# Scan stage of a four-layer kernel: centring through TensorE's matrix, the residual added in PSUM, delta as row tiles, nine GpSimd pairs

## The chip, the cores and the metric

One Trainium2 chip, one core. The metric is device microseconds of one launch: 3828.71 us, the median of three runs (3825.76 to 3829.42). The engines are named as in the profile: PE is TensorE, DVE VectorE, ACT ScalarE, POOL GpSimd, SP SyncE, which issues the DMAs here.

## What is computed

Four layers over images of 96 channels. Only layer 0 is touched: two Mamba blocks over 4 images of 64 x 64 = 4096 positions, followed in the same program by a pooled branch, a depthwise convolution block, and two attention and feed-forward pairs.

```python
mu = seq.mean(-1); var = ((seq - mu) ** 2).mean(-1)
h = (seq - mu) * rsqrt(var + EPS) * ln_g + ln_b
xs, z = split(h @ in_w)                     # 192 channels each
xc = silu(causal conv over 4 taps of xs + conv_b)
dt, B, C = split(xc @ xproj_w)              # 6, 16 and 16 wide
delta = softplus(dt @ dt_w + dt_b)
dA = exp(delta * A);  dBx = delta * B * xc  # per channel and each of 16 states
h_t = dA_t * h_(t-1) + dBx_t                # the scan along the sequence
y = (sum over states of h_t * C) + Dp * xc
seq = seq + (y * silu(z)) @ out_w
```

## The kernel before, in words

`mamba_stage` (lines 142 to 908) runs the two blocks. Channels lie on partitions and positions on the free axis. Two images are worked on as a pair; their 2 x 192 inner channels fill `TILES` = 3 tiles of 128: tile 0 and 1 hold 128 channels of image 0 and 1, tile 2 the remaining 64 of each. The sequence is cut into chunks of N = 512 positions, so there are 2 layers x 2 pairs x 8 chunks = 32 steps (`STEPS`). Each step has `UNITS` = 48 units, one for each tile and state: one scan of 128 x 512.

Every engine's program is written by hand as a loop over the units u = 0 to 47. Engines meet only through semaphores, and each engine works strictly in the order of its program; the numbers in conditions such as `if u == 4` are those positions. In unit u:

- **PE** broadcasts one row of B to 128 partitions for unit u + 2 (`broadcast_b`, L506, bf16), into one of four PSUM slots `m_b_ps` (`B_RING` = 4), which the scan four units before must have left. `sums` (L492, and L485 for the skip term) adds the products of C and h into `m_y_ps` by the identity, 12 units behind (`LAG`).
- **ACT** makes the decay exp(delta * A) (`decay`, L677) four units ahead, and carries the last column of each four scans over (L684).
- **DVE** multiplies the broadcast B by delta * xc (`inflow`, L793) and scans (`scan`, L808).
- **POOL** multiplies two units' states by C at a time (L905).

For units in `POOL_PAIRS` (ten pairs of units before) POOL makes the product of B instead (L874), from B rows which a DMA has broadcast from `bc_rows`; no broadcast on PE and no product on DVE is made for these, and ACT puts their decay into the PSUM slot. The products go into one of `SLOTS` = 5 buffers.

Between these units lies the **front** of the next chunk (`front_step` of each engine): the mean on PE (L404, an all-1/96 matrix), centring on DVE (L724), squares on ACT (L553), the variance on PE (L409), 1/sqrt on ACT (L558, L562), normalising on DVE (L728), scale and shift on ACT (L576), the z projection on PE (L416, L421), the four taps of x (L432, L435), SiLUs on ACT (L588, L593), B, C and dt (L442), splitting B into three bf16 parts (L598 to L610, L735, L859), delta (L450, then L617, L622, L627, L740) and delta * xc on POOL (L862). And the **tail** of the chunk before: the last sums, the gate product (L772), the output projection in two matmuls per image (L518, L519) and the residual added on DVE (L782); then SP stores `m_xr` and loads the next.

PSUM is full: `front` has three banks, shared by all steps of the front and, in bank 2, by the output projection; `m_b_ps` has four and `m_y_ps` one. A step of the front may only overwrite a bank once its last reader is done, which is what `delta_ready`, `z_copied` and `out_added` are for.

PE's order in one unit is: broadcast, tail, sums, front. DVE's is: product of unit u, scan of unit u - 1, tail, gate, front. The front's positions on PE before are mean 0, var 4, z 9, 9 and 20, the taps in `X_AT`, B and C 28 to 30, delta 34 and 35; the tail's output projections 16 and 18.

Of the kernel before, what the change touches and what calls it, by code (L numbers as in the profile page):

```python
# [29 lines left out]
EPS = 1e-5  # L30
EXP_LN = "natural_log_exp_and_others"
# [14 lines left out]
POOL_PAIRS = (3, 5, 7, 9, 11, 13, 17, 19, 21, 23)  # L46
# [43 lines left out]
def pack_mamba(w):  # L90
# [15 lines left out]
    for img in range(2):  # L106
        lo, hi = img * REST, (img + 1) * REST
        factor = slice(img * RANK, (img + 1) * RANK)
        a["dt_w"][:, factor, img] = w["dt_w"][:, :, 0:P]
        a["dt_w"][:, factor, 2, lo:hi] = w["dt_w"][:, :, P:INNER]  # L110
        a["dt_w"][:, 2 * RANK, img] = w["dt_b"][:, 0:P]
        a["dt_w"][:, 2 * RANK, 2, lo:hi] = w["dt_b"][:, P:INNER]
# [34 lines left out]
def mamba_stage(nc, take, g, seq, bc_rows, conv_weights, band_dram):  # L147

    ctx = ExitStack()
    with ctx:  # L150
# [23 lines left out]
        def front_part(name):  # L174
# [5 lines left out]
        dt_w = front_part("dt_w")[0:2 * RANK + 1, :].rearrange("r (t m) -> r t m", m=P)  # L180
# [14 lines left out]
        dts = sb("m_dts", [2 * RANK + 1, N])  # L195
# [26 lines left out]
         skip_ready, y_gated, proj_ready, out_added,  # L222
# [8 lines left out]
             "skip_ready y_gated proj_ready out_added "  # L231
# [24 lines left out]
        def _(sp):  # L256
# [140 lines left out]
        def _(pe):  # L397
            mm = nc.tensor.matmul

            def mean(a, j):  # L400
# [44 lines left out]
            def project_delta(a, t):  # L445
# [4 lines left out]
                mm(front[:, t, :], dt_w[:, t, :], dts[:], start=True, stop=True).then_inc(delta_pre, 1)  # L450

            X_AT = ((11, 12, 13, 13), (16, 19, 19, 21), (23, 24, 27, 27))

            def front_step(u, a, par, done, fresh):


                for j in range(2):
                    if u == (0, 0)[j]: mean(a, j)
                    if u == (4, 4)[j]: var(a, j)
                for t in range(TILES):  # L460
                    if u == (9, 9, 20)[t]:
# [5 lines left out]
                    if u == (28, 29, 30)[t]: project_bc(a, par, t)  # L467
                    if u == (34, 35, 35)[t]: project_delta(a, t)
# [39 lines left out]
            def tail(it, par, before, u, fronts):  # L508
# [39 lines left out]
        def _(act):  # L548
            fn = nc.scalar.activation

            def square(a):
                act.wait_ge(centered, BEGUN + a + 1)
                fn(sq[:], xm[:], ACT.Square).then_inc(squared, 1)  # L553
# [41 lines left out]
            def top_part(a, par):  # L595
# [5 lines left out]
                fn(dts[0:2 * RANK, :], front[2 * STATE_ROWS:X_OUT, 0, :], ACT.Copy).then_inc(dt_copied, 1)  # L601
# [1400 lines left out]
```

## Time and profile before

| | |
|---|---|
| median of three runs | 3828.71 us |
| the profiled execution | 3845.27 us |
| its span, first to last instruction | 3843.5 us |
| scan stage, about | the first 2912 us of the span |
| one chunk in the steady part | 88.75 us |
| mean granted TensorE clock | 0.93 |

The profile is of one execution. Busy shares are time with an instruction at work, over the span; a matmul's end is modelled. In the rows below, a time in square brackets is how long the engine was idle before that instruction, and what ended it; `x4` means four instructions merged. One fp32 matmul of this kernel is two instructions. Line numbers are those of the kernel before.

### The profile page before, as it was taken

Reading aid. Unit: us, or ns where it says so; the run is one execution under the profiler, and the core shown is the slowest. Engines: PE = TensorE matmul, PEld = TensorE weight load, DVE = VectorE, ACT = ScalarE, POOL = GpSimd, SP = SyncE. Lnnn points to the kernel's source line nnn. Section 1 sums busy time; section 2 is a strip of 40 time slices with the busy share of each in tenths; the row PEclk is TensorE's granted clock in tenths of the full one; section 3 lists DMA queues with packets and bytes.
Section 4 is the critical chain, followed back from the end, with each engine's and each line's share of the span. In section 5 each row is a group of like instructions: output and inputs, shape, how many; then the busy total and the mean of one; then the engine's idle time right before and its main releaser. Section 6 shows DMA issues by size and latency. Waiting matters only on the chain. (4 is left out here: it accounts for less than half of the span.)

```text
span 3843.5 us, 47806 instructions
## 1 busy us (share of the span) xinstructions
PE 3307.7 (86%) x11093; PEld 1438.0 (37%) x11093; DVE 3110.5 (81%) x4521; ACT 2219.0 (58%) x3542; POOL 3045.7 (79%) x1670
## 2 busy tenths in 40 slices
PE   6999999998998998999999899899984579977776
PEld 1333333333333333333333333333331243446665
DVE  3888999999999999999999999999995412229995
ACT  4555666665566555566666556655551408856676
POOL 3998999999999999999999999999993000039995
PEclk8999999999999999999999999999997789989998
DMA  4666677777677676667777767666676782330001
GB/s 141 206 200 212 210 216 217 218 218 226 209 221 218 215 224 200 209 212 217 216 219 219 225 209 221 219 214 216 202 220 144 178 200 68 86 102 2 2 26 42
DMA packets 246228, 693.61 MB, mean 180 GB/s; under 512 B 120598, under 2 KB 121688, under 8 KB 194424
## 3 DMA queue, kind: packets, MB, share of 16 engines
q1 hardware_dynamic: 219864, 684.82, 59.1%
q10 hardware_dynamic: 26112, 6.30, 0.7%
q14 instruction: 199, 1.63, 0.1%
q8 instruction: 53, 0.87, 0.1%
HBM read 648.73 MB, written 42.29 MB: 180 GB/s over the span
## 5 line engine op out<-in xcount | busy, mean ns | idle before, releaser
L905 POOL TENSOR_TENSOR m_c_sb<-m_hs,m_c_sb 128x1024 f32<-128x1024 f32 x768 | 1794.0, 2352 | 118.3 <-DVE m_hs L808 73.7
L492 PE MATMUL m_y_ps<-m_c_sb,m_ident 128*128 128x512 f32 x3072 | 1572.7, 619 | 0.0
L808 DVE TENSOR_TENSOR_SCAN m_hs<-m_da,m_carry,m_b_ps 128x512 f32<-128x512 f32 x896 | 1112.3, 1264 | 0.0
L492 PEld LDWEIGHTS m_y_ps<-m_c_sb,m_ident 128*128 128x128 f32 x3072 | 591.3, 198 | 709.7 <-issue 630.2
L808 DVE TENSOR_TENSOR_SCAN m_hs<-m_b_ps,m_carry,m_inflow 128x512 f32<-128x512 f32 x640 | 808.3, 1263 | 0.0
L874 POOL TENSOR_TENSOR m_inflow<-m_du,m_inflow 128x1024 f32<-128x1024 f32 x320 | 753.7, 2355 | 20.3 <-DMA m_inflow<-bc_rows 18.9
L677 ACT ACTIVATE m_b_ps<-m_delta,m_scan_w 128x512 f32<-128x512 f32 x640 | 437.3, 686 | 573.3 <-DVE m_hs L808 573.3
L793 DVE TENSOR_TENSOR m_b_ps<-m_du,m_b_ps 128x512 f32<-128x512 f32 x896 | 608.6, 679 | 150.2 <-PE m_b_ps L506 145.4
L677 ACT ACTIVATE m_da<-m_delta,m_scan_w 128x512 f32<-128x512 f32 x896 | 619.2, 708 | 1.4 <-DVE m_delta L740 0.2
L1888 POOL TENSOR_SCALAR t_hn<-t_tok,t_mv,t_r 128x96 f32<-128x96 f32 x256 | 181.3, 718 | 518.7 <-ACT t_r L1720 518.6
L506 PE MATMUL m_b_ps<-m_b_parts,m_sel 96*128 96x512 bf16 x896 | 354.0, 396 | 188.8 <-DVE m_hs L808 181.7
L506 PEld LDWEIGHTS m_b_ps<-m_b_parts,m_sel 96*128 96x128 bf16 x896 | 89.2, 100 | 547.8 <-DVE m_hs L808 346.9
L432 PE MATMUL m_front<-m_hh,m_x_taps 96*128 96x512 f32 x512 | 246.0, 603 | 1.5 <-ACT m_zr L583 1.5
L553 ACT ACTIVATE m_sq<-m_xm 96x1024 f32<-96x1024 f32 x32 | 33.8, 1057 | 329.6 <-DVE m_xm L724 329.6
L583 ACT ACTIVATE m_zr<-m_front 128x1024 f32<-128x1024 f32 x64 | 51.9, 810 | 172.4 <-PE m_front L421 162.6
L432 PEld LDWEIGHTS m_front<-m_hh,m_x_taps 96*128 96x128 f32 x512 | 98.6, 193 | 129.6 <-issue 128.4
L862 POOL TENSOR_TENSOR m_du<-m_delta,m_xc 128x512 f32<-128x512 f32 x96 | 121.4, 1265 | 30.5 <-DVE m_delta L740 30.5
L416 PE MATMUL m_front<-m_hh,m_front_w 96*128 96x512 f32 x128 | 69.7, 669 | 80.8 <-ACT m_hh L576 80.8
L1811 DVE TENSOR_SCALAR t_a<-t_y,t_b 128x512 f16<-128x512 f16 x192 | 116.6, 660 | 19.4 <-ACT t_y L1754 19.2
L1181 PE MATMUL c_wide_ps<-c_pair_rows,c_band 64*64 64x252 f32 (+3 forms) x1344 | 84.0, 412 | 54.6 <-DMA c_pair_rows<-x_dram 38.6
L435 PE MATMUL m_front<-m_hh,m_x_taps 96*64 96x512 f32 x512 | 130.6, 611 | 0.0
L485 PE MATMUL m_y_ps<-m_xc,m_skip_d 128*128 128x512 f32 x192 | 128.6, 758 | 2.3 <-DVE m_gate L772 2.3
(179 smaller groups left out, 3985.3 us busy)
## 6 DMA issues: line engine op xcount, KB each, us to landing
m_c_sb<-bc_rows SPq DMA_DIRECT2D x256, 1024.0 KB, 4.7
m_c_sb<-bc_rows SPq DMA_DIRECT2D x256, 512.0 KB, 6.3
m_inflow<-bc_rows SPq DMA_DIRECT2D x192, 512.0 KB, 5.7
m_inflow<-bc_rows SPq DMA_DIRECT2D x256, 256.0 KB, 7.2
seq<-m_xr SPq DMA_DIRECT2D x32, 384.0 KB, 8.4
c_band<-band_dram SPq DMA_DIRECT2D x96, 112.0 KB, 3.7
m_xa<-in_x SPq DMA_DIRECT2D x16, 384.0 KB, 6.3
m_xr<-in_x SPq DMA_DIRECT2D x16, 384.0 KB, 5.5
```

The costliest lines, as they stand in the source:

```text
L432: last = mm(front[:, t, :], x_taps[:, k, 0:P], hh[:, t, k:k + N], start=(k == 0), stop=(k == TAPS - 1))
L435: last = mm(front[j * REST:(j + 1) * REST, 2, :], x_taps[:, k, P:INNER], hh[:, j, k:k + N], start=(k == 0), stop=(k == TAPS - 1))
L485: mm(y_ps[:], skip_d[:, t, :], xc[par][:, t, :], start=True, stop=False)
L492: last = mm(y_ps[:], ident[:], c_sb[:, QUAD * (q % C_RING) + slot, :], start=False, stop=(s == QUADS_T - 1 and slot == QUAD - 1))
L506: mm(b_ps[:, u % B_RING, :], chooser(t, s), b_parts[par][:], start=True, stop=True).then_inc(b_ready, 1)
L677: fn(to, delta[par][:, t, :], ACT.Exp, scale=a_neg[:, layer, u:u + 1]).then_inc(da_ready, 1)
L793: tt(slot, du[par][:, u // STATES, :], slot, ALU.mult).then_inc(dbx_ready, 1)
L808: nc.vector.tensor_tensor_scan(hs[:, u % RING, :], factor, inflow_of, carry[:, u:u + 1], ALU.mult, ALU.add).then_inc(h_ready, 1)
L862: nc.gpsimd.tensor_tensor(du[par][:, t, :], delta[par][:, t, :], xc[par][:, t, :], ALU.mult).then_inc(du_ready, 1)
L874: nc.gpsimd.tensor_tensor(inflow_sb[:, slot, :, :], du[par][:, t, :].rearrange("p (o n) -> p o n", o=1).broadcast_to([P, 2, N]), inflow_sb ...
L905: nc.gpsimd.tensor_tensor(c_sb[:, slot + i:slot + i + 2, :], hs[:, u % RING:u % RING + 2, :], c_sb[:, slot + i:slot + i + 2, :], ALU.mult) ...
L1888: last = nc.gpsimd.tensor_scalar(hn[:, k % HN_RING, i, 0:CH], tiles[:, i, :], mv[:, slot, i, 0:1], r[:, slot, i:i + 1], ALU.subtract, ALU. ...
```

## The change

1. **Centring.** The matrix of the first matmul becomes identity minus 1/96 (`centre_w`), so that PE delivers x minus its mean in PSUM. DVE's subtraction goes. ACT squares from PSUM and then copies the centred values to `m_xm`; var waits for that copy.
2. **Residual.** A matmul of `m_xr` by the identity opens the accumulation of the output projection (units 12 and 18), the two projection matmuls add to it (units 16 and 20), and ACT copies the sum back to `m_xr` (`take_xr`, units 17 and 20). DVE's two additions go.
3. **Delta.** ACT copies the 12 rows of dt three times, to partitions 0, 32 and 64 (`ROW` = 32), and each of the three matmuls reads its own 13 rows.
4. **Pairs.** `POOL_PAIRS` has nine pairs, (2, 4, 6, 9, 11, 13, 17, 20, 22), instead of (3, 5, 7, 9, 11, 13, 17, 19, 21, 23).
5. **Positions.** On PE var goes 4 to 3, the third z 20 to 22, some taps move, B and C to 28, 28, 29, delta to 34 for all three. On ACT 1/sqrt goes from 5 and 6 to 4 and 5, the halo from 4 to 7, the copies of z from 10 and 20 to 8 and 22, the splitting of B from 32 and 34 to 30 and 32, abs from 36 to 35. On DVE normalising goes from 8 to 7, the residual of B from 34 to 32, the second delta sum from 42 to 46.

```diff
-POOL_PAIRS = (3, 5, 7, 9, 11, 13, 17, 19, 21, 23)
+POOL_PAIRS = (2, 4, 6, 9, 11, 13, 17, 20, 22)
...
-        dts = sb("m_dts", [2 * RANK + 1, N])
+        dts = sb("m_dts", [TILES * ROW, N])
...
             def load_xa(it, l, pair, c):
-                sp.wait_ge(centered, BEGUN + it)
+                sp.wait_ge(mean_ready, BEGUN + 2 * it)
...
-                mm(front[0:CH, j, :], mean_w[:], xa[:, j, :], start=True, stop=True).then_inc(mean_ready, 1)
+                mm(front[0:CH, j, :], centre_w[:], xa[:, j, :], start=True, stop=True).then_inc(mean_ready, 1)
...
                     pe.wait_ge(squared, BEGUN + a + 1)
+                    pe.wait_ge(centered, BEGUN + a + 1)
...
-                mm(front[:, t, :], dt_w[:, t, :], dts[:], start=True, stop=True).then_inc(delta_pre, 1)
-
-            X_AT = ((11, 12, 13, 13), (16, 19, 19, 21), (23, 24, 27, 27))
+                rows = slice(t * ROW, t * ROW + 2 * RANK + 1)
+                mm(front[:, t, :], dt_w[rows, t, :], dts[rows, :], start=True, stop=True).then_inc(delta_pre, 1)
+
+            X_AT = ((11, 12, 13, 16), (16, 19, 19, 22), (23, 23, 27, 27))
...
-                    if u == (4, 4)[j]: var(a, j)
+                    if u == (3, 3)[j]: var(a, j)
...
-                    if u == (9, 9, 20)[t]:
+                    if u == (9, 9, 22)[t]:
...
-                    if u == (28, 29, 30)[t]: project_bc(a, par, t)
-                    if u == (34, 35, 35)[t]: project_delta(a, t)
+                    if u == (28, 28, 29)[t]: project_bc(a, par, t)
+                    if u == 34: project_delta(a, t)
...
-                    if u == (16, 18)[j]:
+                    if u == (12, 18)[j]:
                         pe.wait_ge(delta_ready, BEGUN + TILES * fronts)
+                        pe.wait_ge(xr_in, BEGUN + 16 * (it + 1))
+                        pe.wait_ge(out_added, BEGUN + 2 * it + j)
+                        mm(front[0:CH, 2, :], ident[0:CH, 0:CH], xr[:, j, :], start=True, stop=False)
+                    if u == (16, 20)[j]:
                         pe.wait_ge(y_gated, BEGUN + TILES * (it + 1))
-                        pe.wait_ge(out_added, BEGUN + 2 * it + j)
-                        mm(front[0:CH, 2, :], out_w[:, before, 0, :], gate[par][:, j, :], start=True, stop=False)
+                        mm(front[0:CH, 2, :], out_w[:, before, 0, :], gate[par][:, j, :], start=False, stop=False)
...
             def square(a):
-                act.wait_ge(centered, BEGUN + a + 1)
-                fn(sq[:], xm[:], ACT.Square).then_inc(squared, 1)
+                act.wait_ge(mean_ready, BEGUN + 2 * (a + 1))
+                fn(sq[:], front[0:CH, 0:2, :], ACT.Square).then_inc(squared, 1)
+                act.wait_ge(normed, BEGUN + a)
+                fn(xm[:], front[0:CH, 0:2, :], ACT.Copy).then_inc(centered, 1)
...
-                fn(dts[0:2 * RANK, :], front[2 * STATE_ROWS:X_OUT, 0, :], ACT.Copy).then_inc(dt_copied, 1)
+                for t in range(TILES):
+                    last = fn(dts[t * ROW:t * ROW + 2 * RANK, :], front[2 * STATE_ROWS:X_OUT, 0, :], ACT.Copy)
+                last.then_inc(dt_copied, 1)
...
+            def take_xr(it, j):
+                act.wait_ge(proj_ready, BEGUN + 2 * it + j + 1)
+                fn(xr[:, j, :], front[0:CH, 2, :], ACT.Copy).then_inc(out_added, 1)
+
+            def tail(it, u):
+                for j in range(2):
+                    if u == (17, 20)[j]: take_xr(it, j)
...
-            def centre(a):
-                dve.wait_ge(mean_ready, BEGUN + 2 * (a + 1))
-                tt(xm[:], xa[:], front[0:CH, 0:2, :], ALU.subtract).then_inc(centered, 1)
...
-                if u == 2: centre(a)
-                if u == 8: normalise(a)
-                if u == 34: residual1(a, par)
+                if u == 7: normalise(a)
+                if u == 32: residual1(a, par)
                 for t in range(TILES):
-                    if u == (42, 42, 47)[t]: softplus_sum(a, par, t)
+                    if u == (42, 46, 47)[t]: softplus_sum(a, par, t)
...
-                for j in range(2):
-                    if u == (17, 21)[j]:
-                        dve.wait_ge(proj_ready, BEGUN + 2 * it + j + 1)
-                        dve.wait_ge(xr_in, BEGUN + 16 * (it + 1))
-                        tt(xr[:, j, :], xr[:, j, :], front[0:CH, 2, :], ALU.add).then_inc(out_added, 1)
...
+            tt(centre_w[:], ident[0:CH, 0:CH], mean_w[:], ALU.subtract).then_inc(centre_ready, 1)
```

## Rows read from the trace of the kernel before

**Rows 1.** The page, busy time and share of the span of each engine.

```profile
PE 3307.7 (86%) x11093; PEld 1438.0 (37%) x11093; DVE 3110.5 (81%) x4521; ACT 2219.0 (58%) x3542; POOL 3045.7 (79%) x1670
```

**Rows 2.** Stretches of time; the columns stand in the first line.

```profile
core 0: us, PE busy (x) PEld busy (x) DVE busy (x) ACT busy (x) POOL busy (x), PEclk, DMA share, GB/s
957.27:1046.02 88.75, 81.03 (x198) 31.09 (x199) 81.86 (x89) 52.81 (x85) 83.75 (x39) 0.96 0.70 216
247.69:339.96 92.27, 84.85 (x199) 32.44 (x198) 82.07 (x89) 52.89 (x84) 83.60 (x39) 0.93 0.68 208
1046.02:1051.36 5.34, 5.34 (x7) 2.15 (x8) 4.97 (x6) 0.97 (x2) 5.34 (x3) 0.52 0.43 176
```

**Rows 3.** Groups by line and shape, 957.27 to 1046.02: busy, mean ns | idle before.

```profile
L905 POOL TENSOR_TENSOR m_c_sb<-m_hs,m_c_sb 128x1024 f32<-128x1024 f32 x25 | 58.4, 2351 | 3.6 <-DVE m_hs L808 2.5 <-issue 1.0
L808 DVE TENSOR_TENSOR_SCAN m_hs<-m_da,m_carry,m_b_ps 128x512 f32<-128x512 f32 x29 | 36.0, 1263 | 0.0
L874 POOL TENSOR_TENSOR m_inflow<-m_du,m_inflow 128x1024 f32<-128x1024 f32 x10 | 23.5, 2353 | 0.6 <-DMA m_inflow<-bc_rows 0.5
L793 DVE TENSOR_TENSOR m_b_ps<-m_du,m_b_ps 128x512 f32<-128x512 f32 x28 | 19.0, 678 | 4.6 <-PE m_b_ps L506 4.5
L724 DVE TENSOR_TENSOR m_xm<-m_xa,m_front 96x1024 f32<-96x1024 f32 x1 | 1.2, 1218 | 0.7 <-PE m_front L404 0.7
L583 ACT ACTIVATE m_zr<-m_front 128x1024 f32<-128x1024 f32 x1 | 1.0, 1023 | 0.0
L601 ACT ACTIVATE m_dts<-m_front 12x512 f32<-12x512 f32 x1 | 0.6, 589 | 0.0
```

**Rows 4.** PE's timeline: start, length, instruction [idle before it].

```profile
957.27 0.61 PE L506 MATMUL m_b_ps<-m_b_parts,m_sel 96*128 96x512 bf16 x1 [5.26 <-DVE m_hs L808]
957.68 1.91 PE L485 MATMUL m_y_ps<-m_xc,m_skip_d 128*128 128x512 f32 x2
...
965.63 1.88 PE L404 MATMUL m_front<-m_xa,m_mean_w 96*96 96x512 f32 x4
967.35 0.38 PE L506 MATMUL m_b_ps<-m_b_parts,m_sel 96*128 96x512 bf16 x1
...
980.65 1.99 PE L416 MATMUL m_front<-m_hh,m_front_w 96*128 96x512 f32 x4 [2.37 <-ACT m_hh L576]
...
1009.45 1.08 PE L435 MATMUL m_front<-m_hh,m_x_taps 96*64 96x512 f32 x4
1010.46 1.13 PE L492 MATMUL m_y_ps<-m_c_sb,m_ident 128*128 128x512 f32 x2
...
1019.99 1.02 PE L485 MATMUL m_y_ps<-m_xc,m_skip_d 128*128 128x512 f32 x2
...
1023.43 0.38 PE L506 MATMUL m_b_ps<-m_b_parts,m_sel 96*128 96x512 bf16 x1
...
1030.48 1.98 PE L450 MATMUL m_front<-m_dts,m_front_w 13*128 13x512 f32 x4
```

**Rows 5.** DVE's timeline in the same chunk: its longest idle times, and the last.

```profile
963.04 0.70 DVE L793 TENSOR_TENSOR m_b_ps<-m_du,m_b_ps 128x512 f32<-128x512 f32 x1 [0.99 <-PE m_b_ps L506]
...
994.98 0.68 DVE L782 TENSOR_TENSOR m_xr<-m_xr,m_front 96x512 f32<-96x512 f32 x1 [1.49 <-PE m_front L519]
...
1001.04 0.70 DVE L793 TENSOR_TENSOR m_b_ps<-m_du,m_b_ps 128x512 f32<-128x512 f32 x1 [1.24 <-PE m_b_ps L506]
...
1007.62 0.70 DVE L793 TENSOR_TENSOR m_b_ps<-m_du,m_b_ps 128x512 f32<-128x512 f32 x1 [1.76 <-PE m_b_ps L506]
...
1023.85 0.70 DVE L793 TENSOR_TENSOR m_b_ps<-m_du,m_b_ps 128x512 f32<-128x512 f32 x1 [0.22 <-PE m_b_ps L506]
```

**Rows 6.** DVE's timeline in the next chunk: the distances of starts.

```profile
1059.22 0.67 DVE L793 TENSOR_TENSOR m_b_ps<-m_du,m_b_ps 128x512 f32<-128x512 f32 x1
1059.81 1.27 DVE L808 TENSOR_TENSOR_SCAN m_hs<-m_da,m_carry,m_b_ps 128x512 f32<-128x512 f32 x1
1060.99 0.67 DVE L793 TENSOR_TENSOR m_b_ps<-m_du,m_b_ps 128x512 f32<-128x512 f32 x1
```

More of the change, by code:

```diff
@@ L30 @@
 EPS = 1e-5
+ROW = 32
 EXP_LN = "natural_log_exp_and_others"
@@ L107, in pack_mamba @@
         lo, hi = img * REST, (img + 1) * REST
[L108 to L112, printed above, removed]
+        for tile, cols, chans in ((img, slice(0, P), slice(0, P)), (2, slice(lo, hi), slice(P, INNER))):
+            at = tile * ROW
+            a["dt_w"][:, at + img * RANK:at + (img + 1) * RANK, tile, cols] = w["dt_w"][:, :, chans]
+            a["dt_w"][:, at + 2 * RANK, tile, cols] = w["dt_b"][:, chans]
         a["out_w"][:, lo:hi, 1] = w["out_w"][:, P:INNER]
@@ L162, in mamba_stage @@
         mean_w = sb("m_mean_w", [CH, CH])
+        centre_w = sb("m_centre_w", [CH, CH])
         sel_raw = sb("m_sel_raw", [SPLIT, STATE_ROWS])
@@ L179, in mamba_stage @@
         x_w = front_part("x_w").rearrange("p (t m) -> p t m", m=X_OUT)
-        dt_w = front_part("dt_w")[0:2 * RANK + 1, :].rearrange("r (t m) -> r t m", m=P)
+        dt_w = front_part("dt_w").rearrange("r (t m) -> r t m", m=P)
         a_neg = scan_w[:, :, columns(SCAN_COLS, "a_log")]
@@ L221, in mamba_stage @@
          b_ready, da_ready, dbx_ready, pool_dbx, h_ready, keep_set, carried, multiplied, summed,
-         skip_ready, y_gated, proj_ready, out_added,
+         skip_ready, y_gated, proj_ready, out_added, centre_ready,
          conv_weights_in, line_zero, line_ready, line_stored) = [sem("m_" + n) for n in (
@@ L230, in mamba_stage @@
              "b_ready da_ready dbx_ready pool_dbx h_ready keep_set carried multiplied summed "
-             "skip_ready y_gated proj_ready out_added "
+             "skip_ready y_gated proj_ready out_added centre_ready "
              "conv_weights_in line_zero line_ready line_stored").split()]
@@ L289, in load_b @@
                         if not fresh:
-                            before = POOL_PAIRS[i - SLOTS] if i >= SLOTS else POOL_PAIRS[i + SLOTS] - UNITS // 2
+                            last = max(k for k in range(len(POOL_PAIRS)) if k % SLOTS == i % SLOTS)
+                            before = POOL_PAIRS[i - SLOTS] if i >= SLOTS else POOL_PAIRS[last] - UNITS // 2
                             sp.wait_ge(h_ready, BEGUN + AHEAD + UNITS * it + 2 * (before + 1))
@@ L542, in _ @@
             pe.wait_ge(sel_ready, BEGUN + 2)
+            pe.wait_ge(centre_ready, BEGUN + 1)
             pe.wait_ge(fills_done, BEGUN + 1)
@@ L635, in front_step @@
                         halo(a, par)
-                if u == 5: rstd(a)
-                if u == 6: rstd_end(a)
+                if u == 4: rstd(a)
+                if u == 5: rstd_end(a)
                 if u == 7: affine(a, fresh)
-                if u == 10: copy_z(a, 0)
-                if u == 20: copy_z(a, 1)
+                if u == 8: copy_z(a, 0)
+                if u == 22: copy_z(a, 1)
                 if u == SILU:
@@ L643, in front_step @@
                     conv_silu(a, par)
-                if u == 32: top_part(a, par)
-                if u == 34: mid_part(a, par)
-                if u == 36: softplus_abs(a)
+                if u == 30: top_part(a, par)
+                if u == 32: mid_part(a, par)
+                if u == 35: softplus_abs(a)
                 if u == 38:
@@ L688, in drain @@
                 carry_over(it - 1, 1 - par, QUADS - 1)
+                for u in range(UNITS):
+                    tail(it - 1, u)
             def chunk(it, par, before, layer, after):
@@ L698, in chunk @@
                             carry_over(it - 1, 1 - par, QUADS - 1)
+                    if before is not None:
+                        tail(it - 1, u)
                     if after is not None:
@@ L842, in _ @@
             dve.wait_ge(consts_in, BEGUN + 32)
+            dve.wait_ge(fills_done, BEGUN + 1)
+            tt(centre_w[:], ident[0:CH, 0:CH], mean_w[:], ALU.subtract).then_inc(centre_ready, 1)
             steps(dve, start, chunk, drain)
```

2 lines of the change are left out of this document (1 added, 1 removed).

## Prediction

> **What bounds the kernel now.** I read the page first, then the stretches of time, the groups by line and shape, and last the timelines of PE and DVE for one chunk. A chunk is one of the 32 steps of the scan stage, 48 units each. The page [rows 1] shows PE, DVE and POOL at 79 to 86% over the whole program, which decides nothing. In one steady chunk, from the start of one broadcast for unit 0 at 957.27 us to the next at 1046.02 us, PE is busy 81.0 us, DVE 81.9, POOL 83.8 and ACT 52.8 of 88.75 [rows 2]. Three engines above 90% and none at 100%: the period is a loop that passes from one to another, and the idle times must say which.
>
> They do. The scans of DVE (L808) are preceded by no idle time, so DVE never waits for POOL's products or decays. It waits 4.6 us for PE's broadcasts of B (L793) and 0.7 for the mean (L724) [rows 3], and 1.49 for the output projection (L782) [rows 5]. POOL waits 2.5 us for the scans. **POOL does not hold the loop**; DVE and PE do. PE's timeline [rows 4] has two waits: 5.26 us ahead of the broadcast of unit 0, for DVE's scan 44, and 2.37 us ahead of the z projection at 980.65, for ACT's normalised input. From there on PE works without a wait past the broadcast of unit 33 at 1023.43, and DVE's idle times in that stretch, 1.49, 1.24, 1.76 and 0.22 us [rows 5], are waits for it. After 1023.85 DVE does not wait until scan 44 is over. So the period is 66.16 us from broadcast 0 to broadcast 33, on PE, and 22.59 us from there to the next broadcast 0, on DVE.
>
> The granted clock is halved (0.52) in the 5.34 us after the 5.26 us of waiting [rows 2]: PE's skip matmul takes 1.91 us instead of 1.02 [rows 4]. That costs PE 2.7 us, of which 0.99 comes through as DVE's wait for broadcast 1 and part of the 0.70 behind it [rows 5].
>
> **Durations.** On a full queue an engine's price is the distance of starts. On DVE a scan costs 1.18 us and a product of 512 columns 0.59 (starts 1059.22, 1059.81, 1060.99) [rows 6]. On PE a full fp32 matmul (two instructions) costs 0.86 (four instructions from 965.63 to 967.35) [rows 4] and a broadcast 0.22.
>
> **POOL, nine pairs instead of ten.** One product fewer, 2.35 us [rows 3], and one load of 512 KB in two transfers less. Off the loop, so it is worth nothing by itself; its price is two more products on DVE (2 x 0.59 = 1.18) and two more broadcasts (0.44 on PE). If POOL had been the bound it would give up to 2.35 us a chunk; the zero idle ahead of L808 speaks against that. POOL's pairs 4 and 6 come two units earlier than 5 and 7, some 3.5 us; the products are issued two quads ahead and DVE never waited for one.
>
> **Centring.** DVE loses L724 and its wait: 1.14 and 0.70 us. PE's mean matmul stays the same size. ACT squares from PSUM at once, then copies 96x1024, priced by the copy L583 of 128x1024 at 1.02 us [rows 3]. The centred copy is there about 2 us after the mean, and PE reaches var, moved to unit 3, about 2.8 us after it (0.22 + 3 x 0.86). No new wait.
>
> **Residual in PSUM.** DVE loses two adds (2 x 0.59) and the 1.49 us wait. PE gains two 96-row matmuls, bounded by zero (PE idle) and 0.86 each; both lie in the stretch where PE never waits, so I take **+1.72 us** whole. ACT gains two copies of 512 columns, 0.59 each as L601 [rows 3]. ACT idles 36 us a chunk [rows 2]; what queues behind a copy that waits for the projection is the decays of units 21 and 24, which the scans want 4 us or more later. SP's store waits on the same count as before, about where it did.
>
> **Delta as row tiles.** Three K=13 matmuls, four instructions of which take 1.98 us (L450) [rows 4]. In three row groups they could overlap. The nearest rows are column tiles: four instructions of L435 take 1.08 us, four full ones of L404 1.88 [rows 4]. The bounds are about 1.1 us for all three (saves 1.9) and 3.0 (saves nothing); I take 1.1. All three now stand ahead of broadcast 37, where before only one did, so with overlap DVE sees no difference and without it waits. ACT pays two more copies of 0.59 (L601) [rows 3], off the loop. The Trainium skill (TensorEngine Tiling (Array Packing), Key Properties) says that tiles load and multiply in parallel, but that a change of tiling mode drains TensorE. The trace agrees on both for column tiles: the pair overlaps, and the L492 behind them takes 1.13 us, where such a pair takes 1.02 elsewhere (L485) [rows 4]. By its first half the sum stands, by its second it would grow by those 0.2 us. The skill's page TensorE: Matmul & The Clock Gate (Part 3) gives four row tiles a measured speedup of 3.07; by it three would pass in about 1.1 us, an estimate from that page that no row here can show.
>
> **Positions, and the new loop.** I follow three pieces.
> (a) DVE from scan 44's end to scan 7's end, on which broadcast 11 now depends (unit 11 was POOL's before, now it is DVE's): 11 scans x 1.18 = 13.0; products 46, 47, 0 to 3, 6, 7 = 4.7; two delta sums (units 46 and 47) = 1.2; normalise 1.14, now at unit 7, priced as L724 of the same shape [rows 3]; the keep scalar and small PE waits 0.5. About **20.6 to 20.9 us**, so broadcast 11 starts at about 978.0. PE would be there at 976.8: mean over at 967.35, then broadcast 3 and three sums (2.8), var 1.72, three broadcasts and five sums (5.0). It waits 1.2 us.
> (b) PE from broadcast 11 to broadcast 33: 0.22 and one sum 0.86, then what took 1023.43 - 980.65 = 42.78, with the same 13 broadcasts, plus 1.72 for the residual and 0.2 for tile changes: **45.8 us**. The x and z positions only change places within it; z's wait for the input goes (input ready about when broadcast 11 is issued), which pays for the wait in (a).
> (c) Broadcast 33 to scan 44's end: 22.59, less the residual of B (moved from unit 34 to 32, 0.59) and one delta sum (moved from 42 to 46, 0.59): **21.4**, and 0.4 more because DVE arrives at product 33 later than its broadcast.
> Sum 88.2 to 88.5; and since DVE is the slower one in (a), the halved clock mostly no longer counts. I take 88.1: **0.65 us less a chunk**, 20 us over 31 chunks. The start loses about 1 us (overlapping deltas against ACT's copies), the end nothing.
>
> The sum is against the profiled execution, 3845.27 us around a span of 3843.5, 16.6 above the median 3828.71. Its chunks 1 and 2 took 92.27 us with the clock at 0.93 [rows 2]; such chunks may be missing in the timed runs. I take the 21 us from the median: 3808.
>
> **Rivals.**
> Nothing changes (3822 to 3836, 0.20). The period of 88.75 has a halved clock in it each time, 0.96 on average [rows 2], and may be held by it: if broadcast 0 comes early while the clock is still down, PE loses half of what was gained. Against it, piece (a) takes the clock off the loop. The Trainium skill (TensorE: Matmul & The Clock Gate, Part 1) says that activity releases the throttle; by it an emptier PE, as behind the shorter deltas, would be no better off.
> Much faster (about 3720 to 3770, 0.17). PE's two waits total 7.6 us; if the moved steps take out those and the halved clock's 2.7 us together, only PE's work is left, bounded below by 88.75 - 7.6 + 0.3 = 81.4 and the clock's 2.7. Half way, 85.3 a chunk, gives 3.4 x 31 = 106 us: 3722. It needs the early part of the front to be quicker than (a), for which no row speaks.
> Slower, the place being the deltas (3850 to 3865, 0.16). If row tiles do not overlap, broadcast 37 comes 1.9 us later; DVE's product 37 has about 0.2 us to spare there, so it waits 1.7. 88.1 + 1.7 = 89.8, +1.05 x 31 = +33: 3861. It decides from the point at which the three take more than 1.3 us.
> Slower by the clock (0.07). The new wait at broadcast 11 brings a second halved spell, as chunks of 92.27 us had: +3.5 x 31 = 3937.
> The forecast has 0.40, from 3795 to 3820.
>
> **How the numbers follow.** 0.2% of this kernel is 7.7 us, about what its measurement can tell from nothing. Faster: forecast 0.40 less its edge 0.02, much faster 0.17, making 0.55. Slower: 0.16 + 0.07 = 0.23. Same: 0.22. The range runs from 3750, inside the much faster case (0.10 below it), to 3861, the deltas' price (0.09 above).
>
> **What the new profile would show.** Right: PE waits about 1.2 us at broadcast 11 and little ahead of z; L782 and L724 gone; DVE still waits for broadcasts 20, 24 and 25, some 4 us together; ACT up by 3.2 us; POOL at 81.4 with more waits; the three deltas within 1.1 us; a period near 88.1. Wrong: deltas one after another; a period of 85.3 or exactly 88.75; PE waiting for ACT at var or z; DVE waiting ahead of a scan, for a decay or for POOL's product. The two steps I trust least are the wait at broadcast 11 and the overlap of row tiles.

## The result, and the profile after

The changed kernel takes 3789.21 us (median of five runs, 3787.18 to 3790.57), the kernel before 3827.35 in the same comparison: a ratio of 0.9892, 95% interval 0.9876 to 0.9908. That is 38 us less where 21 were forecast: the right way, and nearly twice the forecast size. The profiled execution took 3788.14 us, its span 3786.3.

Stretches of time of the changed kernel, two neighbouring chunks from broadcast 0 to broadcast 0, then of each the part up to broadcast 11; columns as in [rows 2]:

```profile
core 0: us, PE busy (x) PEld busy (x) DVE busy (x) ACT busy (x) POOL busy (x), PEclk, DMA share, GB/s
1107.89:1194.53 86.64, 79.96 (x205) 31.27 (x206) 80.32 (x88) 55.70 (x90) 81.35 (x38) 0.97 0.68 215
1020.32:1107.89 87.57, 80.88 (x204) 31.51 (x205) 80.72 (x88) 55.69 (x90) 81.36 (x38) 0.97 0.69 214
1020.32:1041.39 21.07, 19.92 (x43) 8.04 (x44) 20.54 (x24) 10.35 (x17) 21.07 (x11) 0.88 0.64 237
1107.89:1128.02 20.13, 18.82 (x43) 7.80 (x43) 20.13 (x24) 10.34 (x17) 20.13 (x10) 0.92 0.62 252
```

Against [rows 2] POOL works 2.4 us less a chunk, ACT 2.9 more, DVE 1.1 to 1.5 less, PE 0.2 to 1.1 less. The totals alone do not tell which part gains: DVE's fall has the size of the gain, but the runs below include one that gives DVE work back and is faster (residual_dve). The period went from 88.75 to 87.56 on average over 30 chunks, or to about 87.4 without the chunk from 1456.24, in which the second layer begins and which takes 92.34. It no longer repeats: the other chunks swing between 86.64 and 88.2, for the most part with how long the clock is still halved behind broadcast 0, a mean clock of 0.92 against 0.88 over the first part of the two chunks above. In five chunks DVE also waits 0.9 us ahead of a scan.

PE's timeline in the chunk from 1020.32, answering to [rows 4]: start, length, instruction, idle time before it.

```profile
1020.32 0.61 PE L510 MATMUL m_b_ps<-m_b_parts,m_sel 96*128 96x512 bf16 x1 [1.33 <-DVE m_hs L822]
...
1041.39 0.39 PE L510 MATMUL m_b_ps<-m_b_parts,m_sel 96*128 96x512 bf16 x1 [1.05 <-DVE m_hs L822]
1041.62 1.02 PE L496 MATMUL m_y_ps<-m_c_sb,m_ident 128*128 128x512 f32 x2
1042.48 1.88 PE L419 MATMUL m_front<-m_hh,m_front_w 96*128 96x512 f32 x4
...
1086.42 0.38 PE L510 MATMUL m_b_ps<-m_b_parts,m_sel 96*128 96x512 bf16 x1
...
1091.24 1.13 PE L454 MATMUL m_front<-m_dts,m_front_w 13*128 13x512 f32 x6
1092.31 0.39 PE L510 MATMUL m_b_ps<-m_b_parts,m_sel 96*128 96x512 bf16 x1
...
1104.95 0.39 PE L510 MATMUL m_b_ps<-m_b_parts,m_sel 96*128 96x512 bf16 x1 [2.35 <-DVE m_hs L822]
1106.12 0.39 PE L510 MATMUL m_b_ps<-m_b_parts,m_sel 96*128 96x512 bf16 x1 [0.78 <-DVE m_hs L822]
1107.89 0.61 PE L510 MATMUL m_b_ps<-m_b_parts,m_sel 96*128 96x512 bf16 x1 [1.38 <-DVE m_hs L822]
```

The wait of 2.37 us ahead of z (the z projection) is gone; a wait for DVE stands at broadcast 11 (1041.39) instead, z follows it at 1042.48, and PE does not wait up to broadcast 33 at 1086.42. The three deltas (six instructions) take 1.13 us, where four instructions took 1.98 [rows 4]: **the row tiles overlap**. The one wait of 5.26 us is split by the broadcasts of units 46 and 47.

Groups by line and shape in the same chunk, answering to [rows 3]:

```profile
L921 POOL TENSOR_TENSOR m_c_sb<-m_hs,m_c_sb 128x1024 f32<-128x1024 f32 x25 | 58.4, 2354 | 4.9 <-DVE m_hs L822 3.1 <-issue 1.7
L807 DVE TENSOR_TENSOR m_b_ps<-m_du,m_b_ps 128x512 f32<-128x512 f32 x31 | 20.9, 677 | 6.6 <-PE m_b_ps L510 6.5
L643 ACT ACTIVATE m_xr<-m_front 96x512 f32<-96x512 f32 x2 | 1.2, 592 | 4.5 <-PE m_front L526 4.5
L561 ACT ACTIVATE m_sq<-m_front 96x1024 f32<-96x1024 f32 x1 | 1.0, 1021 | 10.0 <-PE m_front L406 10.0
```

And DVE's waits in that chunk, answering to [rows 5]:

```profile
1035.38 0.70 DVE L807 TENSOR_TENSOR m_b_ps<-m_du,m_b_ps 128x512 f32<-128x512 f32 x1 [0.29 <-PE m_b_ps L510]
1060.45 0.70 DVE L807 TENSOR_TENSOR m_b_ps<-m_du,m_b_ps 128x512 f32<-128x512 f32 x1 [2.03 <-PE m_b_ps L510]
1068.98 0.70 DVE L807 TENSOR_TENSOR m_b_ps<-m_du,m_b_ps 128x512 f32<-128x512 f32 x1 [2.37 <-PE m_b_ps L510]
1072.04 0.69 DVE L807 TENSOR_TENSOR m_b_ps<-m_du,m_b_ps 128x512 f32<-128x512 f32 x1 [1.17 <-PE m_b_ps L510]
1076.90 0.70 DVE L807 TENSOR_TENSOR m_b_ps<-m_du,m_b_ps 128x512 f32<-128x512 f32 x1 [0.64 <-PE m_b_ps L510]
```

DVE lost its adds and its subtraction, and waits 6.5 us for broadcasts instead of 4.5 plus 2.2 for the other two. All but 0.3 us of it lies between z and broadcast 33: in that stretch of this kernel PE never waits and so sets the pace, and DVE has room.

### The profile page after: what moved, and what is told of

Same layout as the page of the kernel before. It is cut to its first block and busy times, and to the rows that moved or that the text cites. A ratio compares the mean times of both kernels' runs of the same rounds, so it can differ in the third digit from the quotient of the medians.

```text
span 3786.3 us, 47989 instructions
## 1 busy us (share of the span) xinstructions
PE 3268.6 (86%) x11285; PEld 1439.8 (38%) x11285; DVE 3062.0 (81%) x4490; ACT 2311.4 (61%) x3702; POOL 2970.3 (78%) x1638
## 3 DMA queue, kind: packets, MB, share of 16 engines
q14 instruction: 205, 1.68, 0.1%
## 5 line engine op out<-in xcount | busy, mean ns | idle before, releaser
L496 PE MATMUL m_y_ps<-m_c_sb,m_ident 128*128 128x512 f32 x3072 | 1520.9, 610 | 0.0
L822 DVE TENSOR_TENSOR_SCAN m_hs<-m_da,m_carry,m_b_ps 128x512 f32<-128x512 f32 x960 | 1191.0, 1261 | 5.6 <-DVE m_b_ps L807 4.5
L807 DVE TENSOR_TENSOR m_b_ps<-m_du,m_b_ps 128x512 f32<-128x512 f32 x960 | 645.1, 675 | 202.5 <-PE m_b_ps L510 200.4
L822 DVE TENSOR_TENSOR_SCAN m_hs<-m_b_ps,m_carry,m_inflow 128x512 f32<-128x512 f32 x576 | 727.0, 1262 | 4.1 <-issue 3.9
L890 POOL TENSOR_TENSOR m_inflow<-m_du,m_inflow 128x1024 f32<-128x1024 f32 x288 | 680.4, 2363 | 31.8 <-DMA m_inflow<-bc_rows 31.8
L697 ACT ACTIVATE m_b_ps<-m_delta,m_scan_w 128x512 f32<-128x512 f32 x576 | 388.9, 682 | 332.2 <-DVE m_hs L822 332.2
L510 PE MATMUL m_b_ps<-m_b_parts,m_sel 96*128 96x512 bf16 x960 | 380.4, 397 | 239.6 <-DVE m_hs L822 232.5
L561 ACT ACTIVATE m_sq<-m_front 96x1024 f32<-96x1024 f32 x32 | 32.6, 1019 | 294.1 <-PE m_front L406 294.1
L643 ACT ACTIVATE m_xr<-m_front 96x512 f32<-96x512 f32 x64 | 37.9, 592 | 155.4 <-PE m_front L526 155.4
L704 ACT ACTIVATE m_carry<-m_hs,m_keep_now 128x4 f32<-128x4 f32 x384 | 110.5, 288 | 28.1 <-DVE m_hs L822 28.1
```

The lines of the kernel that those rows point to most:

```text
L496: last = mm(y_ps[:], ident[:], c_sb[:, QUAD * (q % C_RING) + slot, :], start=False, stop=(s == QUADS_T - 1 and slot == QUAD - 1))
L510: mm(b_ps[:, u % B_RING, :], chooser(t, s), b_parts[par][:], start=True, stop=True).then_inc(b_ready, 1)
L697: fn(to, delta[par][:, t, :], ACT.Exp, scale=a_neg[:, layer, u:u + 1]).then_inc(da_ready, 1)
L807: tt(slot, du[par][:, u // STATES, :], slot, ALU.mult).then_inc(dbx_ready, 1)
L822: nc.vector.tensor_tensor_scan(hs[:, u % RING, :], factor, inflow_of, carry[:, u:u + 1], ALU.mult, ALU.add).then_inc(h_ready, 1)
L890: nc.gpsimd.tensor_tensor(inflow_sb[:, slot, :, :], du[par][:, t, :].rearrange("p (o n) -> p o n", o=1).broadcast_to([P, 2, N]), inflow_sb ...
```

## The experiments

For each kernel I read three starts per chunk from PE's timeline, for the 30 full chunks: broadcast 0, the z projection, broadcast 33. The pieces are medians; the period is the mean. It takes in the chunk in which the second layer begins, which is longer in every kernel (89.2 to 97.7 us). "Undone" means that one part of the change is put back as it was before, with the others left in.

| kernel | 0 to z | z to 33 | 33 to next 0 | period | ratio to before (95%) |
|---|---|---|---|---|---|
| before | 23.38 | 42.77 | 22.60 | 89.26 (88.75 steady) | 1 |
| changed | 22.08 | 43.94 | 21.48 | 87.56 | 0.9892 (0.9876 to 0.9908) |
| serial_delta | 21.82 | 43.94 | 23.00 | 89.72 | 1.0028 (1.0012 to 1.0044) |
| residual_dve | 21.59 | 42.36 | 21.48 | 85.69 | 0.9729 (0.9703 to 0.9754) |
| ten_pairs | 20.89 | 45.23 | 21.48 | 87.25 | 0.9847 (0.9824 to 0.9870) |
| head_old | 21.83 | 44.05 | 21.48 | 87.73 | 0.9897 (0.9874 to 0.9920) |
| centre_dve | 23.18 | 44.05 | 21.48 | 89.41 | 1.0033 (1.0017 to 1.0050) |
| before_nine | 22.85 | 42.77 | 23.13 | 88.97 | 0.9989 (0.9971 to 1.0007) |
| filled_before | 22.19 | 44.47 | 23.14 | 90.71 | 1.0080 (1.0054 to 1.0106) |
| filled_after | 22.15 | 43.94 | 21.56 | 88.52 | 0.9960 (0.9946 to 0.9975) |
| taps_apart | 22.12 | 44.29 | 21.47 | 88.08 | 0.9929 (0.9907 to 0.9950) |
| filled_light | 21.51 | 43.94 | 22.92 | 88.71 | 0.9987 (0.9970 to 1.0005) |
| residual_ten | 20.48 | 44.37 | 21.47 | 86.74 | 0.9808 (0.9780 to 0.9836) |
| shift_pairs2 | 22.22 | 42.80 | 20.28 | 85.42 | 0.9726 (0.9699 to 0.9753) |

The median of the kernel before moved between 3827 and 3838 us from one set of runs to the next, so the ratios compare, not the microseconds.

**serial_delta: the delta part undone.**

```diff
-                mm(front[:, t, :], dt_w[rows, t, :], dts[rows, :], start=True, stop=True).then_inc(delta_pre, 1)
+                mm(front[:, t, :], dt_w[0:2 * RANK + 1, t, :], dts[0:2 * RANK + 1, :], start=True, stop=True).then_inc(delta_pre, 1)
...
-                for t in range(TILES):
-                    last = fn(dts[t * ROW:t * ROW + 2 * RANK, :], front[2 * STATE_ROWS:X_OUT, 0, :], ACT.Copy)
-                last.then_inc(dt_copied, 1)
+                fn(dts[0:2 * RANK, :], front[2 * STATE_ROWS:X_OUT, 0, :], ACT.Copy).then_inc(dt_copied, 1)
```

> The changed kernel with its delta part undone: one copy of dt, all three matmuls from rows 0 to 12. Theory of the loop (PE from broadcast 11 to 33, then DVE): three matmuls one after another take 2.8 us where the row tiles take 1.1, broadcast 37 comes 1.7 us later, its product has 0.3 to spare, so the stretch from broadcast 33 to broadcast 0 grows from 21.5 to about 22.9 us and the kernel by 1.45 x 31 = 45, to 3834 us. Rival: PE is idle for some 5 us at the end of each chunk, so it does not matter when the deltas are made: 3789 as it is.

3843.53 us. PE's and DVE's timelines:

```profile
1017.39 2.84 PE L454 MATMUL m_front<-m_dts,m_front_w 13*128 13x512 f32 x6
```
```profile
1020.59 0.70 DVE L805 TENSOR_TENSOR m_b_ps<-m_du,m_b_ps 128x512 f32<-128x512 f32 x1 [1.35 <-PE m_b_ps L510]
```

The six instructions take 2.84 us instead of 1.13, DVE waits 1.35 us for the next broadcast where it waited for none, and the piece from broadcast 33 grows by 1.52 us, where the theory had 1.45. With the other parts in place the delta part is worth more than the whole change: 52 us by the ratios, against 41. PE's idle time at the end of the chunk, 4.5 us a little later, covers none of it, because the broadcast stands behind the deltas in PE's order.

**residual_dve: the residual part undone.**

```diff
-                    if u == (12, 18)[j]:
-                        pe.wait_ge(delta_ready, BEGUN + TILES * fronts)
-                        pe.wait_ge(xr_in, BEGUN + 16 * (it + 1))
-                        pe.wait_ge(out_added, BEGUN + 2 * it + j)
-                        mm(front[0:CH, 2, :], ident[0:CH, 0:CH], xr[:, j, :], start=True, stop=False)
...
-                    if u == (17, 20)[j]: take_xr(it, j)
...
+                    if u == (17, 21)[j]:
+                        dve.wait_ge(proj_ready, BEGUN + 2 * it + j + 1)
+                        dve.wait_ge(xr_in, BEGUN + 16 * (it + 1))
+                        tt(xr[:, j, :], xr[:, j, :], front[0:CH, 2, :], ALU.add).then_inc(out_added, 1)
```

> The changed kernel with its residual part undone: DVE adds the residual in units 17 and 21 and the two identity matmuls go. Theory of the loop: they lie in the stretch of PE that never waits, 45.03 us; it shrinks by 1.7 to 43.3, and DVE has some 7 us of waits there in which its two additions disappear: a period of 85.7 instead of 87.4, 3736 us, faster than the changed kernel. Rival: DVE bounds and the part is what the change lives from; then two additions and their wait come back, 1.2 to 2.7 us a chunk, 3826 to 3870.

3730.26 us, 62 us under the changed kernel by the ratios (0.9892 - 0.9729 = 0.0163 of 3827). Its chunk from 1001.44, PE's timeline and the waits of DVE in it:

```profile
1001.44 0.61 PE L510 MATMUL m_b_ps<-m_b_parts,m_sel 96*128 96x512 bf16 x1 [1.17 <-DVE m_hs L823]
...
1023.02 1.88 PE L419 MATMUL m_front<-m_hh,m_front_w 96*128 96x512 f32 x4
...
1065.38 0.38 PE L510 MATMUL m_b_ps<-m_b_parts,m_sel 96*128 96x512 bf16 x1
...
1086.86 0.61 PE L510 MATMUL m_b_ps<-m_b_parts,m_sel 96*128 96x512 bf16 x1 [1.17 <-DVE m_hs L823]
```
```profile
DVE m_xr L797 <- PE m_front L523: 1.9, 1, 1.9
DVE m_b_ps L808 <- PE m_b_ps L510: 1.7, 3, 0.7
```

PE's stretch from z to broadcast 33 shrinks by 1.58 us, DVE's two adds and their wait of 1.9 us come back and lengthen nothing: its waits for broadcasts fall from 6.5 to 1.7. **The residual in PSUM is a part of the change that costs**: it takes 1.2 us from the engine with room and puts 1.7 on the one without.

**ten_pairs, before_nine: the pairs alone, in either kernel.**

```diff
-POOL_PAIRS = (2, 4, 6, 9, 11, 13, 17, 20, 22)
+POOL_PAIRS = (3, 5, 7, 9, 11, 13, 17, 19, 21, 23)
```

(That is ten_pairs. before_nine makes the opposite replacement in the kernel before, with the slot count that a list of nine needs.)

> The changed kernel with the old ten pairs on POOL. Theory of the loop: POOL holds nothing; broadcast 11 is no longer made, PE's wait moves to the z projection, which now waits for PE itself behind its halved clock or for the input, at about the same time: 0.2 to 0.5 us less a chunk, 3773 to 3789. Rival: POOL bounded, nine pairs gave the gain; then up to 2.35 us a chunk comes back, up to 3860.

> The kernel before with the nine new pairs alone. Theory of the loop: POOL holds nothing; DVE gets two products more, of which one lies in the time it waits for broadcast 1: 0 to 0.5 us more a chunk, 3827 to 3843. Rival: POOL bounded: up to 2.35 us less a chunk, down to 3755.

3772.91 and 3830.20 us. In the changed kernel ten pairs are better by half a per cent (0.9847 against 0.9892); in the kernel before, nine change nothing that can be told. POOL with ten pairs is busy 83.91 of 87.60 us in this kernel and still holds nobody:

```profile
1014.90:1102.50 87.60, 80.43 (x203) 31.20 (x203) 79.54 (x86) 55.97 (x90) 83.91 (x39) 0.97 0.73 219
```

The rival that POOL bounded falls in both.

Two things lie beside that. In ten_pairs z comes earlier, its wait is gone, and PE waits once for DVE inside the stretch from z to broadcast 33, 0.63 us of the 1.29 by which that piece is longer:

```profile
1044.38 0.39 PE L510 MATMUL m_b_ps<-m_b_parts,m_sel 96*128 96x512 bf16 x1 [0.63 <-DVE m_hs L822]
```

And before_nine, with two broadcasts and two products more in each chunk, repeats the same 88.75 us as the kernel before to 0.01 us: the piece from 0 to z is 0.53 us shorter, the last piece 0.53 us longer. A period held by the clock would do that, and so would products that fall just where DVE waited; the two are not told apart here.

**head_old: the positions of the head alone.**

```diff
-                    if u == (3, 3)[j]: var(a, j)
+                    if u == (4, 4)[j]: var(a, j)
...
-                if u == 7:
+                if u == 4:
                     if fresh == 0:
...
-                if u == 4: rstd(a)
-                if u == 5: rstd_end(a)
+                if u == 5: rstd(a)
+                if u == 6: rstd_end(a)
...
-                if u == 7: normalise(a)
+                if u == 8: normalise(a)
```

> The changed kernel with the old positions of the head of the front alone (variance 4, root 5 and 6, halo 4, normalising 8). Theory of the loop: scan 7 ends 1.1 us earlier, but normalising and ACT's scaling follow it, 2.4 us, so z starts 0.3 us later: +9 us, 3798. Rival: the new positions are what took out PE's wait of 2.37 us ahead of z; then 2 us a chunk comes back, 3850.

3791.34 us, within the uncertainty of the changed kernel. The positions that look like the cure of the 2.37 us wait are worth next to nothing: with the old ones z waits 1.09 us for ACT's normalised input instead of standing behind the wait at broadcast 11.

**centre_dve: the centring part undone, with the head's old positions.**

```diff
-                mm(front[0:CH, j, :], centre_w[:], xa[:, j, :], start=True, stop=True).then_inc(mean_ready, 1)
+                mm(front[0:CH, j, :], mean_w[:], xa[:, j, :], start=True, stop=True).then_inc(mean_ready, 1)
...
+            def centre(a):
+                dve.wait_ge(mean_ready, BEGUN + 2 * (a + 1))
+                tt(xm[:], xa[:], front[0:CH, 0:2, :], ALU.subtract).then_inc(centered, 1)
```

> The changed kernel with its centring part undone, and the head of the front at its old positions (variance 4, root 5 and 6, halo 4, normalising 8), since DVE's subtraction stands at unit 2 again. Theory of the loop: DVE gets 1.14 us and the wait for the mean back in the stretch that it bounds, up to 1.8 us a chunk: 3820 to 3845. Rival: PE's matrix bought nothing: 3789 to 3798.

3843.87 us: 1.4% over the changed kernel and over head_old, from which it differs by the centring alone. The piece from broadcast 0 to z grows by 1.35 us in the median, 1.68 in the mean (23.88 against 22.20). The centring lies in the stretch that DVE bounds, so its 1.14 us count in full. Not all of the mean is centring: in six chunks of centre_dve DVE stands still for 2.4 to 3.0 us, 15.4 us together, for nothing that the profile shows, as in the filled kernels below. Without them its 52 us over head_old (by the ratios) are about 37, or 1.2 us a chunk. One of the six:

```profile
1942.33 0.21 DVE L827 TENSOR_SCALAR m_keep_now<-m_ones,m_keep 128x1 f32<-128x1 f32 x1 [2.69 <-issue]
```

**filled_before, filled_after, filled_light: the clock.** PE repeats a broadcast, same values to the same place, where it used to wait.

```diff
+                for _ in range({43: 8, 46: 8, 47: 4}.get(u, 0)):
+                    mm(b_ps[:, u % B_RING, :], chooser(t, s), b_parts[par][:], start=True, stop=True)
                 mm(b_ps[:, u % B_RING, :], chooser(t, s), b_parts[par][:], start=True, stop=True).then_inc(b_ready, 1)
```

(filled_before: `{45: 15}`; filled_light: `{46: 8, 47: 4}`.)

> The kernel before with the broadcast of unit 45 made 16 times instead of once, same values to the same place, so that PE works through 3.2 of its 5.26 us of waiting. Theory: the wait lets the clock fall, and the halved clock behind broadcast 0 reaches DVE as 0.99 us ahead of product 1 and 0.70 ahead of the centring; with the clock kept, 1.2 to 1.7 us less a chunk: 3775 to 3790. Rival: the halved clock falls into time that PE has anyway; nothing changes, 3827.

> The changed kernel with the broadcasts of units 43, 46 and 47 made 9, 9 and 5 times. Theory: the stretch from broadcast 0 to 11 varies from 20.13 to 21.7 us with the time that the clock is still halved in it, and 20.13 is what DVE needs; with the clock kept every chunk takes 86.6 instead of 87.4 on average: 3763. Rival: the variation has another cause and stays: 3789.

> The changed kernel with the broadcasts of units 46 and 47 made 9 and 5 times, unit 43 left alone, so that less is added to PE's program than in the fuller version. Theory: where the halved clock behind broadcast 0 goes away a chunk takes 86.6 us, and the stall of DVE that came in every second chunk of the fuller version goes away or shrinks: 3765 to 3785. Rival: that stall comes with any repeated broadcast: 3810 to 3825.

3863.76, 3819.58 and 3826.80 us: all three slower than the kernel that they fill, against the theory's times, though the mean granted clock of the profiled execution rose, from 0.930 to 0.934 in filled_before and from 0.940 to 0.957 and 0.950 in the other two. The traces show why, in part. In filled_before, two neighbouring chunks:

```profile
1148.54:1237.46 88.92, 83.45 (x214) 32.17 (x214) 81.87 (x89) 52.82 (x85) 83.73 (x39) 0.98 0.70 216
1237.46:1331.80 94.34, 88.14 (x213) 33.86 (x214) 82.17 (x89) 53.23 (x85) 84.17 (x39) 0.92 0.67 203
```

Halved stretches went away behind broadcast 0 (0 to z falls to 21.3 us in the first of these), and came up elsewhere: in the second, where z to broadcast 33 takes 46.08 us and the last piece 26.13 instead of 23.14. Filled_after has chunks with no halved clock near broadcast 0 that take exactly 86.64 us, the shortest of the changed kernel's later chunks too. That fits the theory, by which the halved clock costs the changed kernel up to 0.8 us a chunk (87.4 - 86.64). But 86.64 us is no floor, for of filled_light two neighbouring chunks with a whole clock throughout take 85.20 and 89.38 (and the one ahead of them 91.30):

```profile
591.32:676.52 85.20, 80.53 (x217) 31.79 (x216) 78.87 (x87) 55.45 (x89) 79.68 (x37) 1.00 0.69 210
676.52:765.90 89.38, 80.81 (x217) 31.68 (x217) 80.61 (x88) 55.89 (x90) 81.38 (x38) 1.00 0.66 208
```

In the second DVE stands still, early in the chunk, for nothing that the profile shows:

```profile
683.96 1.27 DVE L824 TENSOR_TENSOR_SCAN m_hs<-m_da,m_carry,m_b_ps 128x512 f32<-128x512 f32 x1
687.42 0.69 DVE L809 TENSOR_TENSOR m_b_ps<-m_du,m_b_ps 128x512 f32<-128x512 f32 x1 [2.18 <-issue]
```

Such waits of 2.0 to 3.5 us came 12 times in the steady part of filled_after, 33 us in all, at most once in two chunks; the engines' loop body is two chunks long, and they lie just behind its turn. What they are I did not test; that stays open. Their 33 us are more than the 26 us (by the ratios) by which filled_after is slower than the changed kernel, so that run does not tell what a whole clock by itself would give. None of the three ways of filling PE's waits made its kernel faster.

**taps_apart: one tap of x back from unit 23 to 24.**

```diff
-            X_AT = ((11, 12, 13, 16), (16, 19, 19, 22), (23, 23, 27, 27))
+            X_AT = ((11, 12, 13, 16), (16, 19, 19, 22), (23, 24, 27, 27))
```

> The changed kernel with one tap of x moved back from unit 23 to 24, so that two pairs of 64-column matmuls no longer stand together. Theory: each stretch of other tile shape costs PE 0.2 us and 0.15 for the pair alone, so the stretch from z to broadcast 33 grows from 43.94 to 44.1 to 44.3 us and the kernel by 5 to 11, to 3794 to 3800. Rival: the stretch is as long as the sum of its matmuls, and does not change: 3789.

3802.48 us; the stretch from z to broadcast 33 grows by 0.35 us, which in 31 chunks is 11 of the 14 us by the ratios. PE's timeline of the changed kernel and of this one; eight instructions of 64 columns together take 1.94 us, apart twice 1.08 and a sum's tile change between:

```profile
1072.79 1.94 PE L438 MATMUL m_front<-m_hh,m_x_taps 96*64 96x512 f32 x8
```
```profile
1074.91 1.08 PE L438 MATMUL m_front<-m_hh,m_x_taps 96*64 96x512 f32 x4
1076.98 1.08 PE L438 MATMUL m_front<-m_hh,m_x_taps 96*64 96x512 f32 x4
```

**residual_ten, shift_pairs2: what is better still.** Both start from residual_dve; the first takes the old ten pairs, the second moves one pair from where PE bounds to where DVE does.

```diff
-POOL_PAIRS = (2, 4, 6, 9, 11, 13, 17, 20, 22)
+POOL_PAIRS = (2, 4, 6, 9, 13, 17, 19, 20, 22)
```

> The changed kernel with two parts undone, the residual and the nine pairs: the residual added by DVE, ten pairs on POOL. Theory of the loop, from the pieces of the two single runs: broadcast 0 to z as with ten pairs (20.5 us), z to broadcast 33 45.2 - 1.6 = 43.6, then 21.5: 85.6 us a chunk, about what the residual alone gave, 3725 to 3735. Rival: POOL or DVE bounds by its total work; DVE has 1.2 us less of it, so 1.2 x 31 = 37 less, 3693.

> The changed kernel with the residual undone and one of the nine POOL pairs moved from units 22 and 23, where DVE waits for PE, to 38 and 39, where DVE bounds. Theory of the loop: the stretch from broadcast 33 to broadcast 0 loses two products, 21.5 - 1.2 = 20.3; PE's stretch gains two broadcasts, 0.4: 84.7 us a chunk, 3707. Rival: only each engine's total counts, and that is unchanged: 3730.

Residual_ten took 3757.70 us where 3725 to 3735 were expected, by the medians worse by 0.8 us a chunk, all of it between z and broadcast 33. PE now waits for DVE inside the stretch that I had taken as PE's alone:

```profile
948.70 0.39 PE L510 MATMUL m_b_ps<-m_b_parts,m_sel 96*128 96x512 bf16 x1 [1.49 <-DVE m_hs L823]
```

With z coming earlier, PE is ahead of DVE there. The pieces of two kernels may not be put together as if they were independent. The pairs show it too: by the ratios ten pairs are 17 us better than nine with the residual on PE, and 30 us worse with it on DVE.

Shift_pairs2 took 3726.46 us, the lowest median of all, but only 4 under residual_dve where 23 were expected, and the two intervals overlap. That is nearer to the time of the rival, 3730, by which only each engine's total counts, than to the theory's 3707. The rival's reason does not fit, for two pieces moved as the theory expected, 21.48 to 20.28 and 42.36 to 42.80; the third took 0.63 of the 0.76 us back. The first 5.5 us behind a broadcast 0, of shift_pairs2 and then of residual_dve:

```profile
999.03:1004.50 5.47, 5.47 (x7) 2.15 (x8) 5.47 (x7) 0.34 (x1) 5.47 (x3) 0.50 0.88 356
```
```profile
1001.44:1006.90 5.46, 5.46 (x10) 2.46 (x11) 5.46 (x7) 0.34 (x1) 5.46 (x3) 0.65 0.68 277
```

The clock is halved over the whole of it in one, over two thirds in the other, and both periods settle at 85.3 to 85.4 us. This fits the mechanism of the prediction's rival "nothing changes", a period held by the clock, in another kernel: if the clock comes back when it did while broadcast 0 comes earlier, the gain is given back. No run held the clock still to prove it.

## Why the prediction was right or wrong

**What bounds: right for this kernel.** That the loop runs over PE from broadcast 11 to 33 and over DVE for the rest, and that POOL holds nothing, is what seven of the runs were built to refute (serial_delta, residual_dve, ten_pairs, before_nine, head_old, centre_dve, taps_apart). None did, and each came out within 11 us of the theory's range or inside it. Outside this kernel it reached less far: in ten_pairs and residual_ten PE waits for DVE inside its own stretch, residual_ten missed by 23 us or more, and shift_pairs2 by 19.

**Row tiles: right.** 1.13 us for all three; the price of no overlap, put at 1.7 us a chunk, was 1.52 in the last piece.

**Residual on PE, +1.72: right** as a term, a little large (1.58 when undone). The prediction had the number that shows it to be a loss and did not say so: DVE's gain was booked in the same part, though DVE has room just where it comes.

**Centring: right**, 1.14 us and some of the wait in the piece that DVE bounds.

**The step that failed is piece (b), "45.8 us".** It was 45.03 in the steady chunks: 0.22, 0.86 and then 43.95 instead of 42.78 + 1.72 + 0.2 = 44.70. I had added 0.2 us "for tile changes", but the new positions have fewer of them: two pairs of 64-column matmuls now stand together, and taking them apart again costs 0.35 us (taps_apart). Together 0.55 of the 0.75 missing; of the rest 0.11 is that z's four instructions took 1.99 us behind a wait [rows 4] and 1.88 without one, and the last tenth is about what the residual came out smaller, 1.58 instead of 1.72. The sign of the term was wrong, then: +0.2 us forecast, -0.35 measured. **Piece (c)** was also too long, 21.48 against 21.8: of the 0.4 us for DVE's lateness at product 33 less than 0.1 came. Both together are 1.1 us a chunk. **Piece (a)** was right: without the chunk in which the layer changes it is about 20.9 on average against 20.6 to 20.9, and it swings from 20.13 to 21.7 with the halved stretch. But the forecast took 88.1 where its pieces sum to 88.2 to 88.5, and those 0.1 to 0.4 us did not come. The balance, 88.1 less about 87.4, is 0.7 us a chunk, some 20 us in 30 chunks, and the forecast of 3808 us missed 3789.21 by 19.

**The clock** was said to leave the loop mostly. It does in the 7 of 30 chunks that take 86.6 to 86.7 us, in which it comes back early (granted clock 0.71 over the first 5.3 us of the chunk from 1107.89). In most of the others it does not (0.51 over the first 5.4 us of that from 1020.32), so "mostly" was too much.

**Rivals.** "Much faster" did not come: of PE's 7.6 us of waits a chunk 6.6 were still there in the chunk from 1020.32, most of them at other broadcasts. Residual_dve reached its range of 3720 to 3770 by another way, PE's work. "Nothing changes" was wrong here; its mechanism fits what shift_pairs2 and before_nine did. "Slower, the place being the deltas" priced the right place. A second halved spell appeared in the changed kernel only in the chunk in which the layer changes; in filled_before it came in others too.

The head's positions, which the prediction credited with taking z's wait out, are worth next to nothing alone (head_old): with them z waits for broadcast 11, without them for the input.

## What to carry to other kernels

Cut the period into the stretches that one engine bounds each, and price every edit in its stretch: an operation moved from DVE to PE where DVE was waiting for PE cost 1.6%, though it took work from an engine that is over 90% busy. An engine's total, and even a wait that a change visibly removes, said less than which wait ended last there. Undo each part of a change by itself: here the others hid one that cost more than the whole gained. And measure two parts together before adding them up: the nine pairs lose beside one form of the residual and gain beside the other.

## What the runs showed of the hardware that was not expected

Three fp32 matmuls of 13 rows in three row groups took 1.13 us against 2.84 one after another, 2.5 times faster. The Trainium skill (TensorE: Matmul & The Clock Gate, Part 3) gives four row tiles 3.07 times; the trace agrees in kind, with 2.5 times for three.

A period seems to be held by the granted clock: 88.75 us in the steady part of the kernel before and of before_nine, which has two products and two broadcasts more, and 85.4 and 85.3 in two kernels whose work differs by 0.8 us a chunk. The kernel before also comes to its period step by step: from 513.16 us on its chunks take 88.94, 88.85, 88.79, 88.77, 88.76 and 88.75, each about half as far off as the last, as it would be if the halved clock gave back half of every shift. No run shows it directly. Keeping PE at work in its waits did not raise a kernel's speed in any of three tries, though it raised the mean granted clock; halved stretches elsewhere and idle time of DVE took it back.

DVE can stand still for 2.0 to 3.5 us at the turn of a loop for nothing that the profile shows, and does so in one kernel and not in its near relatives: these waits came to 33 us in filled_after and 15 in centre_dve, and in the steady part of the changed kernel there was one, of 1.1 us. What decides it is open.
